# High side by both halves of z in one matmul of 512 columns, the cross half added by ScalarE and Pool

### What does this kernel compute?

```python
def adjacent_mat(adj):
    adj = adj + jnp.eye(adj.shape[0], dtype=adj.dtype)
    deg = jnp.sum(adj, axis=1)
    dinv = jnp.where(deg > 0, deg ** (-0.5), 0.0).astype(adj.dtype)
    return dinv[:, None] * adj * dinv[None, :]

y = adj @ adjacent_mat((adj + adj.T) * 0.5) @ x
h = x + y
out = (h - mean(h, -1)) / sqrt(var(h, -1) + 1e-5)     # layernorm over the 512 columns
```

### What does the change do?

High side by high z and by low z become one matmul of 512 columns, so that a product is two matmuls per tile and its result lies in two halves of a PSUM bank: columns 0 to 255 (high by high, and low by high) and 256 to 511 (the cross half, high by low). VectorE adds the first half as before. ScalarE copies the cross half to SBUF (`keep_cross`) after VectorE's addition, and Pool adds it to the output (`add_cross`). The last of the 56 products keeps its three passes. The third sum of sides, a11 - a21, goes from VectorE to Pool. At the start of the second stage, the last block of z and the first sides come earlier in the orders of ScalarE and VectorE, and one pair of transposes moves from the end of the first stage to the middle of it.

```diff
-    HALVES = [2, 3, 2, 2, 2, 2, 3, 3, 2]
+    HALVES = [2, 3, 2, 2, 2, 3, 3, 3, 1]
...
-        SUMS = ["s1", "s2", "s4", "s3"]
+        SUMS = ["s1", "s2", "s4"]
...
 # Pool
+            def third_sum(i):
+                f = side_f[i % 2]
+                pool.wait_ge(s_sum, 3 * i + 2)
+                nc.gpsimd.tensor_tensor(f["s3"], f["a11"], f["a21"], ALU.subtract).then_inc(s_s3, 1)
...
-            for q in range(2 * PAIRS):
-                rstd_of(q)
+            def add_cross(i, s):
+                e, j = i % 2, 7 * i + s
+                r, h = PLACES[s]
+                kept = LAST - 3 if j == LAST - 1 else j
+                pool.wait_ge(s_cp, kept + 1)
+                pool.wait_ge(s_c, kept + 1)
+                pool.wait_ge(s_x2[e], 32 * (i // 2 + 1))
+                y = xy[e][:, r, h * H:h * H + H]
+                nc.gpsimd.tensor_tensor(y, cross[:, kept % 4], y, ALU.add).then_inc(s_cx, 1)
+
+            for i in range(PAIRS):
+                add_cross(i, 0)
+                if i > 0:
+                    rstd_of(2 * i - 1)
+                for s in range(1, 3):
+                    add_cross(i, s)
+                if i + 1 < PAIRS:
+                    third_sum(i + 1)
+                for s in (3, 4, 5, 6) if i < PAIRS - 1 else (3, 4, 6, 5):
+                    add_cross(i, s)
+                rstd_of(2 * i)
+            rstd_of(2 * PAIRS - 1)
...
 # TensorE, multiply2
                 if seen > 0:
                     pe.wait_ge(s_c, seen)
+                    pe.wait_ge(s_cp, seen)
...
-                    last = passes(acc, hi[:, KK[c]], lo[:, KK[c]], z_part(c, b, 1, 0)[:, 0], z_part(c, b, 1, 1)[:, 0],
-                                  s in (0, 1, 5) and c == 0, c == HK - 1, s in (2, 3, 4, 6))
+                    if j == LAST - 1:
+                        last = passes(acc[:, 0:H], hi[:, KK[c]], lo[:, KK[c]], z_part(c, b, 1, 0)[:, 0],
+                                      z_part(c, b, 1, 1)[:, 0], False, c == HK - 1, True)
+                        continue
+                    if c > 0:
+                        nc.tensor.matmul(acc[:, 0:H], lo[:, KK[c]], z_part(c, b, 1, 0)[:, 0], start=False, stop=False,
+                                         skip_group_check=True)
+                    last = nc.tensor.matmul(acc, hi[:, KK[c]], z_both(c, b), start=not onto and c == 0,
+                                            stop=c == HK - 1, skip_group_check=onto)
+                    if c == 0:
+                        nc.tensor.matmul(acc[:, 0:H], lo[:, KK[c]], z_part(c, b, 1, 0)[:, 0], start=False, stop=False,
+                                         skip_group_check=True)
...
 # ScalarE
+            def keep_cross(i, s):
+                j = 7 * i + s
+                if j >= 4:
+                    act.wait_ge(s_cx, j - 3)
+                elif j == 0:
+                    act.wait_ge(s_zl, 4 * HK)
+                act.wait_ge(s_c, j + 1)
+                acc = (acc_x[i % 2], acc_z, acc_x[i % 2], acc_z, acc_x[i % 2], acc_y, acc_x[i % 2])[s]
+                nc.scalar.activation(cross[:, j % 4], acc[:, H:D], ACT.Copy).then_inc(s_cp, 1)
...
-            for j in range(1, RING):
-                side_high(j)
-            z_after(len(REST) - 1)
-            for j in range(RING, LAST):
+            side_high(1)
+            side_high(2)
+            act.wait_ge(s_mm, len(REST))
+            z_made(HK - 1, NB - 1 - G, z_bot, s_zb)
+            act.wait_ge(s_zb, HK)
+            z_high(HK - 1, B21, 2, blocks(z_bot, 2))
+            side_high(3)
+            act.wait_ge(s_zd, 4 * HK)
+            z_high(HK - 1, T2, 3, z_part(HK - 1, T2, 3, 1, False))
+            for j in range(RING, LAST + RING - 1):
+                keep_cross((j - RING) // 7, (j - RING) % 7)
+                if j >= LAST:
+                    continue
                 side_high(j)
                 if j % 7 == 3 and j > 7:
                     normalise(2 * (j // 7) - 2)
...
 # VectorE
             def add_product(i, s):
...
                 if before:
-                    dve.wait_ge(s_c, 7 * i + before)
+                    dve.wait_ge(s_cx, 7 * i + before)
+                if j == LAST - 1:
+                    dve.wait_ge(s_cx, LAST - 1)
                 dve.wait_ge(s_mm2, j + 1)
                 y = xy[e][:, r, h * H:h * H + H]
-                nc.vector.tensor_tensor(y, acc, y, ALU.add).then_inc(s_c, 1)
+                nc.vector.tensor_tensor(y, acc[:, 0:H], y, ALU.add).then_inc(s_c, 1)
 
             def statistics(q):
                 i, r = q // 2, q % 2
                 dve.wait_ge(s_c, 7 * i + (6 if r == 0 else 7))
+                dve.wait_ge(s_cx, 7 * i + (7 if r == 1 or i == PAIRS - 1 else 6))
...
             z_after(len(REST) - 2)
+            side_sum(0, 0)
             dve.wait_ge(s_u8, 1)
             side_low(0)
-            side_sum(0, 0)
             side_sum(0, 1)
             side_low(1)
             side_sum(0, 2)
             side_low(2)
-            side_sum(0, 3)
-            z_after(len(REST) - 1)
+            dve.wait_ge(s_zh, 4 * HK - 1)
+            z_low(HK - 1, B21, 2, blocks(z_bot, 2))
             side_low(3)
+            dve.wait_ge(s_zh, 4 * HK)
+            z_low(HK - 1, T2, 3, z_part(HK - 1, T2, 3, 1, False))
             for i in range(PAIRS):
                 for s in range(7):
                     add_product(i, s)
                     if s == 3 and turns:
                         turn_some(1)
-                    if 1 <= s <= 4 and i + 1 < PAIRS:
+                    if 1 <= s <= 3 and i + 1 < PAIRS:
                         side_sum(i + 1, s - 1)
                     if s >= 5:
                         statistics(2 * i + s - 5)
                     side_low(7 * i + s + RING)
```

More of the change, by code:

```diff
@@ L112, in build @@
         z_top = at("z_top", [P, D], F32, zs_at)[:]
+        cross = at("cross", [P, 4, H], F32, zs_at)
         z_bot = at("z_bot", [P, D], F32, zs_at + D * F)[:]
@@ L135, in z_part, with z_both @@
             return of.rearrange("p (n h a) c -> p n h a c", n=n, h=2)[:, :, h]
+        def z_both(c, b):
+            if c < ON_FLY and b in (B11, B21, B22):
+                return z_early_r[:, Z_PLACE[c], (B11, B21, B22).index(b)]
+            if c < ON_FLY:
+                p, q = REST[c], b - T1
+            elif b in (T2, T3, T4):
+                p, q = KK[c] + HK, b - T2
+            else:
+                p, q = KK[c], (B11, T1, B21, B22).index(b)
+            return store_lo[:, CB * q:CB * q + CB, p - 1]
         def slot_pair(name, where):
@@ L183, in build @@
         acc_rest = [ps[:, G + 3], csum, ps[:, G + 2]]
-        acc_x = [ps[:, 0, 0:H], ps[:, 1, 0:H]]
-        acc_y, acc_z = ps[:, 2, 0:H], ps[:, 3, 0:H]
+        acc_x = [ps[:, 0], ps[:, 1]]
+        acc_y, acc_z = ps[:, 2], ps[:, 3]
         s_const = sem("constants_made")
@@ L237, in build @@
         s_sum = sem("sum_made")
+        s_s3 = sem("third_sum_made")
         s_hi2 = sem("hi2_ready")
@@ L242, in build @@
         s_c = sem("product_added")
+        s_cp = sem("cross_part_copied")
+        s_cx = sem("cross_part_added")
         s_stat = sem("stats_made")
@@ L364, in build @@
         LAST = 7 * PAIRS
+        PLACES = ((0, 0), (1, 1), (0, 1), (0, 1), (1, 1), (0, 0), (1, 0))
         @block.sync
@@ L412, in load_side @@
                     sp.wait_ge(s_mm2, 7 * (i - 2) + done)
-                    if name in ("a11", "a22"):
-                        sp.wait_ge(s_sum, 4 * (i - 2) + 4)
+                    if name == "a11":
+                        sp.wait_ge(s_s3, i - 1)
                 for t in range(CB):
@@ L534, in _ @@
                 c, top, bottom = parts_after(n)
+                if n == len(REST) - 1:
+                    third_sum(0)
                 if top:
@@ L718, in multiply2 @@
                     pe.wait_ge(s_c, seen)
+                    pe.wait_ge(s_cp, seen)
                 hi, lo = ring[j % RING], low_of(j)
+                onto = s in (2, 3, 4, 6)
                 for c in range(HK):
@@ L828, in side_high @@
                 if name in SUMS:
-                    act.wait_ge(s_sum, 4 * i + SUMS.index(name) + 1)
+                    act.wait_ge(s_sum, 3 * i + SUMS.index(name) + 1)
+                elif name == "s3":
+                    act.wait_ge(s_s3, i + 1)
                 else:
@@ L1052, in _ @@
                     rest_low(n + 2)
-                turn_some(1)
+                turn_some(min(HALVES[n], 2) - 1)
                 z_after(n)
-                turn_some(HALVES[n] - 2)
+                turn_some(max(HALVES[n], 2) - 2)
             def side_sum(i, n):
@@ L1070, in side_sum @@
                     a, b, op = f["s1"], f["a11"], ALU.subtract
-                elif name == "s4":
+                else:
                     dve.wait_ge(s_raw["a12"][e], loaded)
@@ L1075, in side_sum @@
                     a, b, op = f["a12"], f["s2"], ALU.subtract
-                else:
-                    a, b, op = f["a11"], f["a21"], ALU.subtract
                 if n > 0:
```

(4 more changed lines are left out.)

### What did one profiled run look like?

The page is one execution under the profiler, slowest core; times in us unless marked ns, Lnnn a source line. Parts: engine busy times, 40 slices in busy tenths (PEclk is TensorE's granted clock), DMA queues, the critical chain, the costliest instruction groups (busy, mean ns, idle before and its releaser), DMA issues.

```text
span 397.8 us, 6771 instructions
## 1 busy us (share of the span) xinstructions
PE 381.8 (96%) x2457; PEld 345.0 (87%) x2457; DVE 312.4 (79%) x514; ACT 171.1 (43%) x254; POOL 118.0 (30%) x162
## 2 busy tenths in 40 slices
PE   8999999999999999999999939999999999999994
PEld 7777887878888888888888839999999999999994
DVE  1777889887757689977775778899999999999743
ACT  1555445532345444434342423636363545454520
POOL 1155665631233135523230020304040404040301
PEclk9999999999999999999999969999999999999999
DMA  7999865477364877776686992778696768665001
GB/s 228 342 343 346 233 191 170 141 201 243 105 211 148 271 233 228 230 261 201 228 265 180 231 226 76 194 224 217 199 227 197 210 208 215 208 169 150 28 26 54
DMA packets 69009, 80.15 MB, mean 201 GB/s; under 512 B 6256, under 2 KB 55280, under 8 KB 68976
## 3 DMA queue, kind: packets, MB, share of 16 engines
q1 hardware_dynamic: 68976, 79.72, 67.3%
HBM read 58.72 MB, written 20.97 MB: 200 GB/s over the span
## 4 chain that ended last, share of the span: by engine, by line
PE 81%; DVE 6%; issue 3%; DMA 3%; SPq 2%; POOL 2%; ACT 1%; POOLq 0%; DVEq 0%; ACTq 0%
PE ps L567 24%; PE ps L569 24%; PE ps L568 24%; PE ps L603 4%; PE ps L611 2%; PE ps L573 2%; DMA turned_rows<-turned 2%; DVE turned L992 2%; POOL store L518 1%; SPq L400 1%; SPq L416 1%; DMA a<-turned_rows 1%; DVE s L1080 1%; DVE store_lo L962 1%; PE ps L584 1%
## 5 line engine op out<-in xcount | busy, mean ns | idle before, releaser
L567 PE MATMUL ps<-store_lo,ring 128*128 128x256 f32 x328 | 93.9, 286 | 6.2 <-DVE xy L1100 6.2
L568 PE MATMUL ps<-store_lo,ring 128*128 128x256 f32 x328 | 93.7, 286 | 0.0
L567 PE MATMUL ps<-u_hi,w_hi 128*128 128x512 f32 x176 | 69.6, 396 | 0.0
L567 PEld LDWEIGHTS ps<-store_lo,ring 128*128 128x128 f32 x328 | 63.9, 195 | 6.3 <-DVE s_r L1087 6.3
L569 PE MATMUL ps<-u_hi,store_lo 128*128 128x512 f32 x176 | 68.5, 389 | 0.0
L568 PE MATMUL ps<-u_lo,w_hi 128*128 128x512 f32 x176 | 68.5, 389 | 0.0
L568 PEld LDWEIGHTS ps<-store_lo,ring 128*128 128x128 f32 x328 | 63.9, 195 | 0.0
L992 DVE STREAM_TRANSPOSE turned<-strips 128x512 f32<-128x512 f32 x52 | 52.2, 1084 | 14.3 <-DMA turned_rows<-turned 13.2
L554 POOL TENSOR_SCALAR minus_mean<-mean_var 128x1 f32<-128x1 f32 x14 | 15.5, 1107 | 110.9 <-DVE mean_var L1110 110.9
L832 ACT ACTIVATE ring<-a 128x1024 fp32r<-128x1024 f32 x32 | 33.7, 1056 | 32.9 <-PE ps L569 29.7
L832 ACT ACTIVATE ring<-s 128x1024 fp32r<-128x1024 f32 x24 | 25.5, 1061 | 44.5 <-PE ps L569 38.2
(11 more groups left out here) (124 smaller groups left out, 824.2 us busy)
## 6 DMA issues: line engine op xcount, KB each, us to landing
a<-turned_rows SPq DMA_DIRECT2D x128, 128.0 KB, 3.4
strips<-adj SPq DMA_DIRECT2D x104, 128.0 KB, 3.0
turned_rows<-turned SPq DMA_DIRECT2D x26, 512.0 KB, 3.7
u_x<-x SPq DMA_DIRECT2D x16, 256.0 KB, 4.4
xy<-x SPq DMA_DIRECT2D x16, 256.0 KB, 2.9
out<-xy SPq DMA_DIRECT2D x16, 256.0 KB, 3.7
lots_s<-adj SPq DMA_DIRECT2D x13, 256.0 KB, 4.2
strips_late<-adj SPq DMA_DIRECT2D x24, 128.0 KB, 3.2
```

What stands on the lines that cost most here:

```text
L567: nc.tensor.matmul(out_, hi, mov_hi, start=first, stop=False, skip_group_check=onto)
L568: nc.tensor.matmul(out_, hi, mov_lo, start=False, stop=False, skip_group_check=onto)
```

### What were the times without the change?

| what | before |
|---|---|
| time, median of 3 runs | 399.09 us (398.67 to 399.65) |
| the profiled execution: time / span | 399.59 / 397.8 us |
| granted TensorE clock, mean | 0.989 |
| busy: TensorE / VectorE / ScalarE / Pool | 381.8 / 312.4 / 171.1 / 118.0 us |
| longest wait of TensorE | 6.2 us, for an addition of VectorE, ended at 234.8 us |

### Did it help?

Change in run time: +9.6%.

The changed kernel takes 437.64 us (median of 4 runs, 436.82 to 437.96) against 398.92 for the kernel before (median of 4 runs, one more than in the table above): ratio 1.0963, 95% interval 1.0946 to 1.0981. It is 38.7 us slower. The profiled execution has a span of 436.2 us, 38.4 us more.

A forecast was written before the change was run, and what follows sets the result against it. A closed chain over VectorE and ScalarE, plus waits for Pool, was to bound the second stage at 25 to 26.5 us a pair: 399 + 34 over six pairs - 3 at the start = 430 us, range 416 to 441.

The forecast's parts named there:

- The chain with the copy: Second stage, per product: addition 0.42, copy 0.38, rounding 1.06, subtraction 1.22 us close into one chain, 3.08 us, 21.6 a pair.
- The waits for Pool: Second stage: a pair's statistics wait for Pool's addition, 0.8 us each; ScalarE's normalisations wait for Pool, about 1 us each.
- The two statistics: VectorE, each pair: both wait for Pool's addition, 0.84 us after the copy, pushing back a subtraction some 0.8 us each.
- The two normalisations: ScalarE, each pair: both wait for Pool's scalar operation behind a cross addition and delay the next copy about 1 us each.
- The price of 1.11 us: Pool's scalar operation, which now follows a cross addition and which both normalisations on ScalarE wait for: 1.11 us.
- The third sum: Second stage: the third sum's move shortens nothing on the chain of addition, copy, rounding and subtraction.
- product 3's excess: In six pairs, two transposes of 1.08 us add some 1.4 us.
- the first and the last: Pairs at the ends of the second stage: they add little beyond the 34 us counted over six full pairs.
- the stall of 6.2 us: Start of the second stage: the earlier last z block cuts about 3 us of this stall.
- a tenth of the stage: TensorE: passes of 512 and 256 columns spare a weight load per tile, perhaps a tenth of its time, if fed.

### Why the forecast of a slowdown was right, and where its terms were off

**The main cause.** The change moved work off TensorE's stream into orders that made the second stage a chain over VectorE, ScalarE and Pool. On ScalarE the copy of the cross half, which waits for VectorE's addition, stood ahead of the next rounding, and the normalisation, which waits for Pool, ahead of the rounding after it; on VectorE the statistics, which wait for Pool's addition, stood ahead of the subtraction. With all work of the change kept and only these three orders altered (rounding ahead of the copy, statistics behind the subtraction, normalisation two products later), the kernel took 406.99 us instead of 437.64: 30.7 of the 38.7 us lost came back, about 80%. The wide matmuls, the copies, Pool's additions and its third sum are all still in that kernel, so none of them by itself is the main cause. The first of the three alone gave 435.17, the first two 435.40, as each time another of the chains then held the pair. That TensorE set the pace is ruled out by the waits: VectorE's additions waited for a product twice, 3.1 us in all.

**The chain with the copy: right.** The prediction's central step was that addition, copy, rounding and subtraction close into one chain of 3.08 us per product, more than the 2.86 to 2.88 us at which TensorE ran before. Measured, from one addition to the next: 3.01 to 3.02 us in every product with nothing else in it. The copy alone, put into the kernel before without any other part of the change, made it 411.66 us against 398.87. The chain's own excess over 2.88 us is only 0.14 us per product, 1.0 us of the 5.8 us that a pair lost. The rest came as waits could no longer be made up for. Before, the product with the transposes took 4.52 us too, but the others followed at 2.23 to 2.95 us, and the pair took 20.13 us, that of TensorE's seven products; in the changed kernel no product of such a pair followed in less than 3.0 us, and each further wait added to the pair in full. The prediction added its terms that way.

**The waits for Pool: right in kind, one of four sizes wrong.** The two statistics were to cost 0.8 us each: products 5 and 6 (of 0 to 6 in a pair) took 3.85 us, 0.83 more than the chain. The two normalisations were to cost 1 us each, as Pool's operation on one column was priced at 1.11 us: one cost 1.0 us (product 1, 4.02), the other nothing (product 0, 3.02). With Pool's additions left out of the changed kernel products 5, 6 and 1 went to 3.0 us, and the kernel to 425.65. The price of 1.11 us was one paid beside VectorE: in the kernel before, that operation ran from 311.90 to 313.01 us, beside a subtraction of VectorE from 311.73 to 312.92. In the changed kernel it took 0.23 us, and the one-column operation behind it 0.21 us in the first normalisation and 1.07 in the second, where a subtraction of VectorE had begun just before it and ended, at 311.99, just before it too:

```profile
310.76 1.23 DVE L1162 TENSOR_TENSOR a_r<-a,ring 128x1024 fp32r<-128x1024 f32 x1 [1.46 <-ACT ring L890]
...
307.15 0.21 POOL L580 TENSOR_SCALAR var_eps<-mean_var 128x1 f32<-128x1 f32 x1
...
310.99 1.07 POOL L580 TENSOR_SCALAR var_eps<-mean_var 128x1 f32<-128x1 f32 x1
```

**The third sum: wrong.** The prediction said that its move to Pool shortens nothing on the chain; it lengthens it. The prediction put product 3's excess down to the transposes, 1.4 us in six pairs. It was 2.0 us in seven, the seventh having no transposes: there VectorE's sum took 3.09 us beside Pool's 3.39. In the six others VectorE's subtraction took 1.75 us instead of 1.2, beside the addition that Pool had to put off behind its sum. With the third sum put back on VectorE the kernel took 432.61 us, 5.0 less. Before, the whole of Pool's and VectorE's overlap in the second stage had been operations of one column on Pool.

**The sum.** A pair of row blocks came to 25.94 us, in the forecast 25 to 26.5; before it took 20.13. In part this is luck: the prediction's terms for a pair (21.6 for the chain, 1.6, 2 and 1.4) add up to 26.6, and errors that partly cancelled, a chain 0.4 us too long, a normalisation that cost nothing and the 0.6 us of Pool's third sum, brought it near 25.94. The excess was counted over six full pairs, 34 us, with the first and the last said to add little. The six took 35.1 us more; the term that was too small is the first pair, which was as long a chain and took 4.5 us more. That is 5.6 of the 7.6 us by which the forecast of 430 us fell short; the last pair added 1.0. At the start of the stage the stall of 6.2 us became 4.9, and the first addition came 2.2 us sooner, not 3, as Pool's third sum of the first pair ran beside VectorE's fourth (3.42 us for one that takes 1.22).

**What TensorE gains: far less than was said.** The prediction put it at perhaps a tenth of the stage. In the matmul timeline of the changed kernel the pair of one tile starts every 0.35 us, 0.23 for 512 columns and 0.12 for 256, against three times 0.12 before:

```profile
304.10 0.40 PE L776 MATMUL ps<-z_early_r,ring 128*128 128x512 f32 x1
304.33 0.28 PE L774 MATMUL ps<-z_early_r,a_lo_r 128*128 128x256 f32 x1
304.45 0.39 PE L776 MATMUL ps<-z_early_r,ring 128*128 128x512 f32 x1
```

So a product of eight tiles took about 2.8 us when it was fed (in the kernel with the three orders altered, additions that waited for TensorE came 2.71 to 2.82 us apart) against 2.88: some 0.1 us, times 56 about 5 us in all. At that rate even a perfect order would not have won the tenth, some 16 us.

**What stays open.** The kernel with the three orders altered is still 7.8 us slower than before. Its trace shows 21.4 us a pair, with product 3 at 5.04 us (4.52 before), in which VectorE never idles and its subtraction takes 1.75 us beside an addition of Pool of 1.72, product 2 at 3.88, in part as an addition on VectorE waits for Pool's, and the statistics waiting 11.6 us for Pool in all. Which of these makes up the rest was not tried. Nor was the later normalisation by itself, so that the 30.7 us are not shared out among the three orders; nor a copy that does not wait for the addition: the two read halves of one PSUM bank.

### What carries over to other kernels?

An instruction that is moved to an idle engine brings its waits with it, and everything behind it on that engine inherits them: follow the chain once round, from an addition to the next, and compare that length with the bottleneck's time per step, here 3.02 against 2.88 us, before counting any gain. Where the chain is the longer, add every other wait in full: an engine in it has no time left to catch up. Put instructions that others wait for ahead of those that wait for others. When several such chains overlap, opening one (435.17 us) proves nothing against the cause; look at which iteration grew.

### What did the runs show of the hardware that was not expected?

VectorE's operations on two operands in SBUF and Pool's exclude one another almost entirely, transposes don't. In the changed kernel's timeline the fourth sum on VectorE took 3.09 us beside a Pool operation of 3.39, and a subtraction 1.75 us beside one of 1.70; in the run without Pool's additions a subtraction took 3.23 us beside a Pool operation of 2.41 us that had begun 0.25 us before it, close to 2.41 - 0.25 + 1.2. Of the 3.39 us on Pool itself, about 1 us was such a wait, as a subtraction of VectorE ran until 396.99 us. The transposes did not suffer: in the timeline of the changed kernel two of them took 2.04 us, nearly all of it beside Pool's third sum (2.08 us in the kernel before, at 323.75 us, with Pool idle):

```profile
319.42 2.04 DVE L1069 STREAM_TRANSPOSE turned_late<-strips_late 128x512 f32<-128x512 f32 x2
...
318.04 3.40 POOL L549 TENSOR_TENSOR a<-a,a 128x1024 f32<-128x1024 f32 x1
```

The Trainium skill states this rule: by "SBUF — State Buffer", section "Who interferes with whom", a VectorE instruction with two inputs in SBUF contends with a GpSimd (Pool) instruction that reads SBUF; the port pair that they share is an exclusive lock, and the order of issue decides who blocks. An instruction with at most one input in SBUF does not contend, outside VectorE's two-port modes. The trace agrees, with 3.09 and 3.23 us for the former, and for the latter 2.04, and 0.41 for an addition with one operand in PSUM, at 396.91 us, beside the Pool operation of 3.39.

The mean granted clock was 0.87 from 230 to 270 us, where a wait of 4.9 us ended at 233.06, and 0.96 in the windows from 270 to 390 us, where TensorE now waited up to 2.4 us between its products; before, it was 1.00 from 245 to 380 us, where TensorE was busy throughout. After one wait, of 2.36 us until 299.20, it was 0.50 until 302.50 (the lower level, 1.2 GHz): a tile's two matmuls took 0.64 us there instead of 0.35. The additions hardly waited for that, 3.1 us over the whole stage.
